# First router's logits from wider v and out products in the attention stage, rows stored in its last batch, experts' weights loaded into spent buffers

## The edit

The router's weights, centred by their mean, become eight more columns of `wv` and (through `Wout`) of `wo`. The v product and the out product of a batch then give 136 columns instead of 128 and take two PSUM banks, and the sum of the two extra parts is the unnormalised logit; for batch 0 the v part is a product of its own (`vlogit`). In batch 7 the new jobs `stat` and `xn` take the statistics of batches 0 to 6, scale the logits, write the normalised rows into a buffer, copy the residual beside them on GpSimd, and SyncE stores whole rows; batch 7's own follow at the end of the stage. The first route stage starts at the maximum of the logits and stores only the top probability, one number to a row. The experts' weights share their space in SBUF with buffers of even batches and are loaded in batch 7. Two of batch 7's norms move ahead of its last half unit, the rest of the tail is put in another order, and eleven matmuls without use are added there. Rows in DRAM are ordered by partition first. The second route stage keeps its own statistics, transposes and products.

```diff
 def plan():
...
-    opening = [("feat", 0, 0, 0), ("kweight", 0, 0, 0), ("turn", 0, 0, 0), ("k2weight", 0, 0, 0), ("proj", 0, 0, 0),
-               ("proj", 0, 1, 0), ("turn", 1, 0, 0), ("proj", 0, 2, 0), ("proj", 1, 0, 0), ("proj", 1, 1, 0),
-               ("proj", 1, 2, 0), ("v", 0, 0, 0)]
-    jobs = [(*job, k % 6) for k, job in enumerate(opening)]
+    opening = [("feat", 0, 0, 0), ("kweight", 0, 0, 1), ("turn", 0, 0, 2), ("k2weight", 0, 0, 3), ("rmean", 0, 0, 0),
+               ("proj", 0, 0, 4), ("proj", 0, 1, 5), ("turn", 1, 0, 0), ("proj", 0, 2, 1), ("proj", 1, 0, 2), ("proj", 1, 1, 3),
+               ("proj", 1, 2, 4), ("v", 0, 0, 5), ("vlogit", 0, 0, 0)]
...
+
+    def both_banks(kind, b):
+        jobs.append((kind, b, 0, 0, 4))
+
+    def bankless(kind, b):
+        jobs.append((kind, b, 0, 0, 0))
 
...
                 jobs.append(("max", 0, 2 * n - 6, 0, 4))
+            if n == UNITS - 1 and not after:
+                extra("norm", b, 0)
+                extra("norm", b, 1)
...
                 if ahead:
                     extra("proj", b + 2, 2)
-                if after:
-                    extra("v", b + 1, 0)
+            if n == (6 if behind else 2) and after:
+                both_banks("v", b + 1)
             if n == 5 and behind:
                 extra("back", b - 1, 0)
                 extra("back", b - 1, 1)
             if n == 7 and behind:
-                extra("out", b - 1, 0)
+                both_banks("out", b - 1)
             if n == 7 and not behind:
                 extra("negmax", 0, 0)
+            if not after and (n < 6 or n == 8):
+                bankless("stat", min(n, B - 2))
+            if not after and 1 <= n < 6:
+                bankless("xn", n - 1)
+            if not after and n in (9, 10):
+                bankless("xn", n - 4)
+            if (b, n) == (0, 12):
+                extra("wturn", 0, 0)
+            if (b, n) == (0, 13):
+                extra("wlogit", 0, 0)
             if n >= 8 and after:
                 jobs.append(("max", b + 1, n - 8, 0, 4))
-    for kind, count in (("norm", 4), ("back", 2), ("out", 1)):
-        for n in range(count):
-            extra(kind, B - 1, n)
+    jobs += [("back", B - 1, 0, 0, 0), ("norm", B - 1, 2, 0, 4), ("norm", B - 1, 3, 0, 5), ("idle", B - 1, 8, 0, 1),
+             ("back", B - 1, 1, 0, 0), ("idle", B - 1, 3, 0, 1), ("out", B - 1, 0, 0, 2)]
+    bankless("stat", B - 1)
+    bankless("xn", B - 1)
     return jobs
...
+        room_at = [0]
+
+        def room(size, dtype=F32):
+            lo = room_at[0]
+            room_at[0] += size
+            view = weights.room[:, lo:lo + size]
+            return view if dtype == F32 else view.bitcast(dtype)
+
+        qs = [room(NP * T // 2, BF16).rearrange("p (h t) -> p h t", h=NP), sb("qs1", [P, NP, T], BF16)]
+        vpad = [room(NW * H * 32).rearrange("p (w h r) -> p w h r", w=NW, h=H), sb("vpad1", [P, NW, H, 32])]
...
-        wo = sb("wo", [P, 2, P])
-        wq, wk, wv = sb("wq", [P, P]), sb("wk", [P, P]), sb("wv", [P, P])
+        wo = sb("wo", [P, 2, P + E])
+        wq, wk, wv = sb("wq", [P, P]), sb("wk", [P, P]), sb("wv", [P, P + E])
...
+        def quarters(bank):
+            return wide(bank).rearrange("p (t c) -> p t c", c=2 * P)
...
+            def store_rows(b):
+                sp.wait_ge(rxn_s, b + 1)
+                sp.wait_ge(rcopy_s, b + 1)
+                sp.dma_start(rows_dram.rearrange("(p t) d -> p t d", p=P)[:, b * TPB:b * TPB + TPB, :],
+                             rows[:, b % 2]).then_inc(router.rows[b % 2], 16)
...
+            for b in range(5):
+                store_rows(b)
+            sp.wait_ge(exped, scores_read(B - 2, NU - 1, 1))
+            sp.wait_ge(pv_s, unit_no(B - 2, NU - 1) + 1)
+            sp.wait_ge(parts_s, 3 * B)
+            weights.load(sp)
+            for b in range(5, B):
+                store_rows(b)
...
             for kind, b, n, a, slot in jobs:
                 if kind == "v":
                     u = b % 2
-                    pool.wait_ge(vready, 2 * b + 2)
+                    pool.wait_ge(vready, 3 * b + 3)
                     if b:
-                        pool.wait_ge(masked_s, masks(b - 1, 2 if b == 1 else 4))
+                        pool.wait_ge(masked_s, masks(b - 1, 2 if b == 1 else 6))
                     else:
                         pool.wait_ge(vpad_s[1], 2)
...
+                if kind == "stat":
+                    part = slice(b * TPB, b * TPB + TPB)
+                    pool.wait_ge(rstat_s, b + 1)
+                    ch.link(nc.gpsimd.tensor_scalar(rstd[:, part], mv[:, part, 1], EPS_LN, None, ALU.add))
+                    nc.gpsimd.tensor_tensor(rstd[:, part], rstd[:, part], half[:, part], ALU.pow).then_inc(rscale_s, 1)
+                    if b >= 2:
+                        pool.wait_ge(router.rows[b % 2], 16 * (b // 2))
+                    nc.gpsimd.tensor_copy(rows[:, b % 2, :, P + 1:], X[:, part, :]).then_inc(rcopy_s, 1)
...
+                    tiles = quarters(slot)[:, :, 0:P] if b else ps.rearrange("p (t c) -> p t c", c=P)
                     for s in range(2):
-                        nc.scalar.activation(values(u, 1, s), ps[:, 0:T].rearrange("p (t h s d) -> p s t h d", t=TPB, s=2, d=HD)[:, s],
+                        nc.scalar.activation(values(u, 1, s), tiles.rearrange("p t (h s d) -> p s t h d", s=2, d=HD)[:, s],
                                              ACT.Copy).then_inc(vready, 1)
+                    if b:
+                        nc.scalar.activation(hr[:, b * TPB:b * TPB + TPB, :], quarters(slot)[:, :, P:P + E], ACT.Copy).then_inc(vready, 1)
+                if kind == "vlogit":
+                    act.wait_ge(vlogit_ps, 1)
+                    nc.scalar.activation(hr[:, 0:TPB, :], ps[:, 0:TPB * E].rearrange("p (t e) -> p t e", e=E), ACT.Copy).then_inc(vready, 1)
+                if kind == "wturn":
+                    act.wait_ge(woT_ps, 1)
+                    for k, dst in enumerate((feat, wkpT)):
+                        nc.scalar.activation(dst[:], ps[:, P * k:P * k + P], ACT.Copy).then_inc(woT_s, 1)
...
                 if kind == "out":
+                    part = slice(b * TPB, b * TPB + TPB)
+                    dve.wait_ge(resid_s, b + 1)
+                    dve.wait_ge(vready, 3 * b + 3)
+                    ch.link(V.tensor_tensor(hr[:, part, :], hr[:, part, :], unscale[:, part].unsqueeze(2).broadcast_to([P, TPB, E]),
+                                            ALU.mult))
                     dve.wait_ge(ojob, b + 1)
-                    dve.wait_ge(resid_s, b + 1)
-                    x = X[:, b * TPB:b * TPB + TPB, :].rearrange("p t d -> p (t d)")
-                    V.tensor_tensor(x, ps[:, 0:T], x, ALU.add).then_inc(added, 1)
+                    V.tensor_tensor(X[:, part, :], quarters(slot)[:, :, 0:P], X[:, part, :], ALU.add).then_inc(added, 1)
+                    V.tensor_tensor(router.logit[:, part, :], quarters(slot)[:, :, P:P + E], hr[:, part, :], ALU.add).then_inc(raw_s, 1)
+                if kind == "stat":
+                    dve.wait_ge(added, b + 1)
+                    for t in range(b * TPB, b * TPB + TPB):
+                        st = V.bn_stats(stats[:, t, :], X[:, t, :])
+                    ch.link(st)
+                    for t in range(b * TPB, b * TPB + TPB):
+                        agg = V.bn_aggr(mv[:, t, :], stats[:, t, :])
+                    agg.then_inc(rstat_s, 1)
+                if kind == "xn":
+                    part = slice(b * TPB, b * TPB + TPB)
+                    dve.wait_ge(rscale_s, b + 1)
+                    dve.wait_ge(router.loaded, 16)
+                    dve.wait_ge(raw_s, b + 1)
+                    if b == 0:
+                        dve.wait_ge(column_s, 1)
+                    scores = router.logit[:, part, :]
+                    ch.link(V.tensor_tensor(scores, scores, rstd[:, part].unsqueeze(2).broadcast_to([P, TPB, E]), ALU.mult))
+                    V.tensor_tensor(scores, scores, router.rb[:].unsqueeze(1).broadcast_to([P, TPB, E]), ALU.add)
+                    if b >= 2:
+                        dve.wait_ge(router.rows[u], 16 * (b // 2))
+                    for t in range(TPB):
+                        k = b * TPB + t
+                        h = V.tensor_scalar(rows[:, u, t, 0:P], X[:, k, :], mv[:, k, 0:1], rstd[:, k:k + 1], ALU.subtract, ALU.mult)
+                    h.then_inc(rxn_s, 1)
+                if kind == "rmean":
+                    dve.wait_ge(rmean_ps, 1)
+                    dve.wait_ge(router.rw_loaded, 16)
+                    V.tensor_tensor(wv[:, P:], router.rw[:], ps[:, 0:E], ALU.subtract).then_inc(rwc_s, 1)
+                if kind == "wlogit":
+                    dve.wait_ge(wlogit_ps, 1)
+                    V.tensor_copy(wo[:, :, P:], ps[:, 0:2 * E].rearrange("p (k e) -> p k e", k=2)).then_inc(wlogit_s, 1)
...
                 if kind == "v":
-                    take(slot, 1, vready, 2 * b + 2)
```

(146 more changed lines are left out.)

58 lines of the change are left out of this document (35 added, 23 removed).

## What the kernel has to compute

```python
def attention(x):                       # B, T, 128; 16 heads of 8
    h = rmsnorm(x, norm_w)
    q, k, v = h @ Wq, h @ Wk, h @ Wv
    lin = linear_attention_causal(taylor(q @ Wqf), taylor(k @ Wkf), v)
    win = sliding_window_attention(q, k, v)         # window 64
    return x + concatenate([lin, win]) @ Wout

def experts(x):                         # 4096 tokens, 8 experts
    logits = x @ router_w + router_b
    route = softmax(logits)
    best, which = max(route), argmax(route)
    a, g = split(x @ w1[which], 2)
    return (silu(a) * g @ w2[which]) * best

x = x + attention(_layernorm(x))
x = x + experts(_layernorm(x))
x = x + recurrence(_layernorm(x))
x = x + experts(_layernorm(x))
```

## Baseline

| What | us |
|---|---|
| Median of 3 runs (lowest to highest) | 863.35 (859.09 to 863.88) |
| Profiled execution | 858.89 |
| Its span in the trace | 856.9 |
| Busy over the span: PE / VectorE / ScalarE / GpSimd | 710.3 / 481.6 / 417.1 / 393.9 |
| Batch 7's units from 360 to 388: the same four | 26.10 / 7.26 / 22.78 / 14.12 |
| From 395 to 428: the same four | 21.52 / 21.99 / 5.20 / 9.40 |
| From 428 to 450: the same four | 7.45 / 15.90 / 2.55 / 0.00 |

### Its profile

One profiled execution on the slowest core, in us unless ns is written; L12 is line 12 of the kernel. 1 busy time (PEld: TensorE's weight loads), 2 busy tenths in 40 slices (PEclk: granted clock), 3 DMA queues, 4 the chain that ended last, 5 costly groups with the idle time before them and its releaser, 6 DMA issues. The chain is left out here.

```text
span 856.9 us, 23507 instructions
## 1 busy us (share of the span) xinstructions
PE 710.3 (83%) x9087; PEld 498.1 (58%) x9087; DVE 481.6 (56%) x1109; ACT 417.1 (49%) x595; POOL 393.9 (46%) x638
## 2 busy tenths in 40 slices
PE   5776999999998989997737999993997472999996
PEld 3332545454545445545726999992443372999995
DVE  6863455555555544523775555552899556455553
ACT  6344577767777767783113333332765111333331
POOL 6566142424242424250404666654686302566644
PEclk9897899999999999999557999996999655999999
DMA  5667443535344433000992222213000416222221
GB/s 163 154 178 179 94 135 78 154 74 134 85 115 119 123 88 74 6 4 3 213 285 56 65 66 64 66 48 107 1 0 1 83 18 118 55 64 65 65 52 24
DMA packets 67243, 74.49 MB, mean 87 GB/s; under 512 B 10812, under 2 KB 59582, under 8 KB 65025
## 3 DMA queue, kind: packets, MB, share of 16 engines
q1 hardware_dynamic: 60896, 58.07, 28.3%
q0 software_dynamic: 6240, 14.93, 6.5%
HBM read 40.63 MB, written 32.80 MB: 86 GB/s over the span
## 5 line engine op out<-in xcount | busy, mean ns | idle before, releaser
L520 ACT ACTIVATE prob<-scores 128x768 f32<-128x768 f32 (+1 forms) x192 | 165.1, 882 | 78.1 <-PE scores L647 76.9
L459 POOL TENSOR_SCALAR_AFFINE_SELECT prob<-prob 128x256 f32<-128x256 f32 x256 | 101.1, 410 | 202.3 <-ACT prob L520 200.6
L1206 PE MATMUL ffn_banks<-ffn_xTs,ffn_w1c 128*128 128x128 f32 x1248 | 156.8, 280 | 1.4 <-DVE ffn_xTs L1175 1.4
L1206 PEld LDWEIGHTS ffn_banks<-ffn_xTs,ffn_w1c 128*128 128x128 f32 x1248 | 149.9, 196 | 1.9 <-issue 1.9
L695 PE MATMUL acc<-prob,vpad 128*32 128x64 f32 (+4 forms) x3072 | 131.0, 300 | 9.6 <-issue 9.6
L1146 ACT ACTIVATE ffn_sa<-ffn_banks 128x512 f32<-128x512 f32 x78 | 46.6, 597 | 159.1 <-PE ffn_banks L1206 159.1
L618 DVE TENSOR_REDUCE mx<-scores 128x8 f32<-128x1024 f32 x64 | 78.4, 1224 | 75.3 <-PE scores L676 75.3
L1098 POOL DMA_INDIRECT ffn_xt<-ffn_xn_dram,tokens x78 | 76.4, 979 | 88.2 <-POOLq L853 32.6
L1217 PE MATMUL ffn_banks<-w2s,ffn_hgT 128*128 x624 | 89.9, 287 | 4.3 <-DVE ffn_hgT L1186 2.0
L1217 PEld LDWEIGHTS ffn_banks<-w2s,ffn_hgT 128*128 128x128 f32 x624 | 75.6, 191 | 22.0 <-issue 22.0
L524 ACT ACTIVATE prob<-scores 128x1024 f32<-128x1024 f32 x64 | 65.1, 1024 | 30.7 <-PE scores L661 29.0
(11 more groups left out here) (211 smaller groups left out, 1093.0 us busy)
## 6 DMA issues: line engine op xcount, KB each, us to landing
parts_dram<-parts SPq DMA_DIRECT2D x40, 256.0 KB, 2.9
ks<-parts_dram SPq DMA_DIRECT2D x16, 384.0 KB, 4.6
qs<-parts_dram SPq DMA_DIRECT2D x14, 384.0 KB, 4.5
k2s<-parts_dram SPq DMA_DIRECT2D x14, 384.0 KB, 4.6
parts_dram<-parts SPq DMA_DIRECT2D x40, 128.0 KB, 2.9
ffn_xn_dram<-xn SPq DMA_DIRECT2D x8, 516.0 KB, 9.8
ffn_xn_dram<-X SPq DMA_DIRECT2D x8, 512.0 KB, 9.7
w1s<-in_L_ffn_w_dram SPq DMA_DIRECT2D x8, 512.0 KB, 8.0
```

Of the source, the lines that this page charges most:

```text
L459: sel = nc.gpsimd.affine_select(out=m, in_=m, compare_op=ALU.is_ge, fill=0.0, base=0, pattern=[[0, 2], [1, P]], channel_multiplier=-1)
L520: nc.scalar.activation(prob[:, n % RP, a, :].rearrange("p (h n) -> p h n", h=2)[:, :, 0:w], sc[:, slot:slot + 2, 0:w], ACT.Square, bias=1. ...
L1206: mm = nc.tensor.matmul(up[:, s % 2, a, P * k:P * k + P], w1c[:, s % 2, a, P * k:P * k + P], xT[:, s % R, :], start=True, stop=True)
```

## A guess before measuring

The prediction took a serial passage after the attention stage's last addition as the bound around the change; 21 us gained less 3 (wider products), 2 (batch 7) and 1 (store) gives 15 us, so 848 us, range 836 to 860.

## Timing with the edit

Faster: a run takes 1.0% less time than it did.

Over 20 runs each, the changed kernel took 855.22 us (median; 848.75 to 861.10) and the kernel before 863.53 us (858.05 to 870.91). The ratio is 0.9899, with a 95% interval from 0.9874 to 0.9923: about 8.3 us or 1% less. The profiled execution took 849.24 us with a span of 847.2 us; before it was 858.89 us with a span of 856.9 us.

The account below looks back on a forecast made before the run.

Parts of the forecast that it names:

- The gain at the stage border: Last attention addition to maximum of the logits, 27.3 us before: about 6 us stay, about 21 us go.
- The cost of batch 7: Attention stage, batch 7: VectorE has room, GpSimd gets seven pieces of some 3 us between masks; 2 us allowed.
- The four-byte store: Route stage: top probabilities' 4096 four-byte pieces fit into the 15.7 us to its end, 0 to 2 us over.
- The tail: End of the attention stage: counted as even; two norms leave it, but their transposes stand before the last half unit.
- The wider products and shared banks: Attention stage: v, out and maxima wait for each other more, 0.3 to 0.5 us in seven batches, 3 us.

## Looking back

### Why the prediction was right on the stage border and wrong on batch 7

The prediction was 848 us, 15 us less than before; the kernel came to 855.22 us, 8.3 us less (863.53 before, ratio 0.9899 with an interval of 0.9874 to 0.9923). **The main cause: the removal of the route stage's statistics, transposes and logits gave 21.9 us, and about 11 us of that were lost in batch 7 of the attention stage, which takes 55.4 to 56.1 us instead of 44.65, because the moved statistics and row jobs (the jobs, below) and the moved load of the experts' weights (the load) hold up TensorE there.** Batch 7 is timed from the issue of the store of its negated maxima to the end of its last addition to X; with neither the moved jobs nor the load in it, it took 44.11 us. Each of these lengths is from one profile; only the changed kernel has two, which differ by 0.8 us.

- **The gain at the stage border was right.** Forecast were some 21 us, for statistics, rows, transposes and logits that leave the end of the stage. From the end of the last addition to X to the maximum of the logits it was 27.3 us and is now 5.5 us; what stays there of batch 7's own share was put at 6 us.
- **The cost of batch 7 was the step that failed.** The prediction read VectorE's free time (7.26 us busy of 28) as room. It saw that GpSimd's seven pieces stand between masks that the sums wait for, took them at some 3 us each, and allowed 2 us for their effect. A piece takes 1.9 us, but the jobs cost 5.5 us: with the weights loaded elsewhere, batch 7 took 49.61 us with the jobs and 44.11 us without them. In both engines' programs the jobs stand ahead of work that TensorE needs next: in the kernel with the jobs and without the load it waited 1.2 us for a copy of sums behind VectorE's rows, and 1.21 and 2.86 us for masks behind GpSimd's pieces. Of the last wait, 1.5 us came from GpSimd's own wait for a stored row buffer: with three buffers instead of two it was 1.32 us and the batch 1.5 us shorter.
- **The weight load was missing from the sum.** The prediction does not speak of it, neither of its leaving the route stage nor of what it costs where it goes to. With the jobs behind the last unit, batch 7 took 47.92 us with the load and 44.11 us without it: 3.8 us, all in the last units. About 2.2 us of this are longer stops of TensorE with no wait in the trace (1.55 and 2.83 us, against one of 2.14 us without the load), and 1.6 us are slower sums behind the longer stop (160 of them take 4.24 us instead of 2.65). In the changed kernel, with the jobs in place, it is alike: the weights fill the DMA engines until 404 (372 GB/s from 398), TensorE stands still for 1.55, 3.11 and, behind the load, 0.33 us, 5.0 us in all, where the same TensorE program without the load stands for 0.36 and 1.59 us, 2.0 in all, and the sums behind the long stop run at a granted clock of 0.57 (406 to 410).
- **What the load delays is an inference.** TensorE may wait for its own instructions, which come by DMA: the DMA queue for instructions moves blocks of some 16 KB in this stretch, the longer stop ends shortly after the stream, and stops of this length come and go with the stream. The Trainium skill, in "Runtime: NRT & Kernel Launch", section "Instruction fetch mechanics", says that each engine's sequencer fetches its instructions in blocks of 16 KiB by a DMA queue of its own and that the crossing of a block is mostly hidden. The trace agrees with the blocks; if the stops are such crossings, it does not agree with the hiding (0.47 and 1.72 us before the change, up to 3.11 us with the load). Against the inference stands that a block's own transfer was no longer with the stream, estimated at 1.1 us by the queue's share of the engines' time (1.7% of 16 engines over 4 us) against 0.9 to 1.3 us without it (1.4 to 2.0%); a delay would have to lie ahead of the transfer, which no run here shows.
- **The two together cost 2 to 3 us more than their sum.** Jobs 5.5 and load 3.8 make 9.3 us; with both, batch 7 is 11.3 to 12.0 us longer than with neither. Most of the surplus lies ahead of the last units. There, in both profiles of the changed kernel, the granted clock of TensorE fell behind its longer wait for masks, while the weights streamed (0.76 from 383 to 390 and, in the second profile, 0.70 from 390 to 394), that is in part to the lower of its two levels (1.2 instead of 2.4 GHz), and the sums behind that wait took 1.77 and 1.49 us instead of 1.07. In the first profile the clock had fallen once before (0.66 from 378 to 383), so that an out product took 3.77 us instead of 2.12. That fall was not the load's, whose first transfer was issued at 382.45, and it cost nothing that shows: the sums behind the product waited for masks until 6.87 us after its start, and in the second profile, where the product took 2.12 us, until 6.86. Without the load the clock stayed at 1.00 there, although one of the waits was nearly as long (2.86 us against 3.08). Why it fell in one case and not in the other stays open.
- **Moving the load back does not help by itself.** With the load in the route stage and the jobs in batch 7, the kernel took 847.87 us against 857.63 before on that chip, ratio 0.9898 (0.9827 to 0.9969), the same ratio as the change. Batch 7 is 5.8 to 6.5 us shorter, but the store of the probabilities waits behind the loads on SyncE's queue, and the experts' stage starts 7.8 us after VectorE's last operation instead of 1.0. The route stage, cut by 21.9 us ahead of it, no longer hides the load; the kernel before did hide it.
- **The four-byte store fitted, as forecast.** It was expected to fit under the rest of the route stage with 0 to 2 us over. It landed 7.8 us after its issue; the rest takes some 16 us, and nothing was over.
- **The tail was counted as even, and was**: with neither jobs nor load in batch 7, its last part took 16.87 us against 16.94 before.
- **The wider products and shared banks, put at 3 us for seven batches, show no such cost.** Six profiles are of kernels that are alike up to batch 7; of the kernel before there is one. From the store of batch 1's negated maxima to that of batch 7's, six batches with the wider products took 245.3 to 249.5 us (247.6 on average), and 249.3 before; a part of the 3 us could hide in this spread. What came later is the opening: the store of batch 0's maxima was issued 66.8 to 74.6 us after the start, and at 64.2 before. The prediction had no term for the opening, whose jobs and banks the change also alters; which of this delays it was not tested. Part of it is made up in the batches that follow, and the store of batch 7's maxima was issued 363.7 us after the start on average, 361.7 before, within a spread of 12. With these 2 us the account closes: 21.9 less 11.1 less 2 is 8.8 us, against 8.3 measured; with a spread of that size this is no proof.
- **The measured time lay in the range of 836 to 860 us in part by luck.** Batch 7 cost some 9 us more than the 2 us allowed. The store's 1 us that was not needed, a border better by 0.9 us, and a start of batch 7 later by 2 us where 3 were put for another reason, made up for some 3 us of it.

### What to carry to other kernels

Work that is moved off the end into an earlier stage is paid for there by the order of each engine's program, not by the engine's idle share: look for the operation that the bottleneck waits for next and stands behind the moved piece. Ask of a moved load where its bytes now run, who else needs the DMA engines at that time, and what the place it left can still hide once it is shorter. To price two causes that stand in one stretch, take away each and both, and time the stretch between two marks that all kernels share; here the changed kernel repeated its stretch within 0.8 us in two profiles, while the time at which the stretch began varied by 12 in six profiles of kernels that are alike up to it.

### What the runs showed of the hardware

- A full DMA stream (372 GB/s) lengthens stops of TensorE that show no wait: 1.55, 3.11 and 0.33 us with the weights' stream, against 0.36 and 1.59 us in the same TensorE program without it; without the jobs, 1.55 and 2.83 us against one of 2.14. What TensorE waits for in them is not shown.
- 4096 four-byte pieces to DRAM, each in a row of its own, were issued in 0.58 us by one DMA and landed 7.8 us after the issue, while four stores of 1024 pieces of 516 bytes took 6.55 us to issue and a median of 9.9 us to land. The four stores ran beside the weights' load (285 GB/s from 428 to 450), the one store beside next to nothing, so the difference is not one of size alone.
- The power on GpSimd takes 1.06 us for four columns and 1.67 us for eight; a copy of 512 columns takes 0.61 us.
